# Last context rows by DMA to 32 partitions each, first loads and products in another order, the second pair normalised on GpSimd

## The chip, the cores and the metric

One Trainium2 chip, one of its cores. The time is the device time of the whole kernel in microseconds. The kernel is written in Bass: each engine has an instruction stream of its own, and the streams meet only at semaphores (`wait_ge`, `then_inc`).

## The reference

The input is x [32, 32, 256], that is 32 batches of 32 tokens, and a context [32, 257, 256] with 257 keys for each batch. All is float32. There are three layers, each with a residual:

```python
x = x + xattn(layernorm(x), ctx, ctx)      # q = n Wq^T + bq, k = c Wk^T + bk, v = c Wv^T + bv; softmax(q k^T) v
x = x + favor(layernorm(x))                # 16 heads of 64, 128 random features, causal linear attention, Wo
x = x + ffn(layernorm(x))                  # activations and weights quantised, 256 -> 1024 -> GELU -> 256
```

The change lies in the first layer alone, the cross-attention. The softmax has no scale and runs over 257 keys: 256 and a last one.

## The kernel before

The 1,024 tokens are eight groups of 128 (NG = 8): a group g holds four batches (BG = 4) of 32 tokens (T = 32), batch b of the group on partitions 32b to 32b + 31. PSUM has eight banks, b0 to b7.

**The first layer.** The kernel forms m = Wq Wk^T once (`m_mm`, lines 1117 to 1122) and a bias u and a row v1 from bq, bk (`bias_u`, `bias_v1`). Two groups make a pair j. For a pair: layernorm statistics (`stats(0, ...)` on VectorE, L711 to L716), the reciprocal root on GpSimd (`x_rstd(j)`, L333), normalisation on VectorE (`x_norm(g)`, L721, into `xn`, a ring of four groups), transposes on TensorE (`xT(j)`, L1151), a split of the result into a high part (ScalarE, L463) and a low part (VectorE, L735), and the products with m (`qk(j)`, L1166 to L1174), copied to `qkT` by ScalarE (L479). `t_bias(j)` (L742, L749) is a scalar per token for the softmax bias.

Then the loop over iterations i = 0 to 8, written out by hand in the same manner on each engine. Iteration i does for group i: `scores(i)` (L1186, from the loaded transposed context cT), the row maximum and bias (`softmax_bias`, L787 to L789), exp (L487), the transposes of the probabilities (`pTt`, L1197), their copy (`pTc`), and `avm` (L1218), the product with the context cn for keys 0 to 255. The last key is added by VectorE: `avc(g)` (L798) computes av = cl[g] * prob[:, 256] + b4, where `cl[:, g, :]` must hold in each partition the last context row of that partition's batch. For group i - 1 the iteration does `avTt`, `wv` (the product with Wv), the residual `x1` (L804), the statistics of the second layernorm and `x2_norm` (L721), and for groups i - 2 and i - 3 the transposes `nT` and `values`, which belong to the second layer. TensorE works through this strictly in the order written, VectorE likewise.

**How cl comes about before.** VectorE zeroes a tile `clc` (L754). ScalarE's queue waits for that and loads the last rows into partitions 0, 32, 64 and 96 of it (lines 542 to 545, four loads of 8 KB). VectorE makes `spread`, a 128 x 128 matrix of zeros and ones out of the identity (L760). TensorE multiplies: `last_keys(j)` (L1209), one product with 512 columns for two groups, writes each row to 32 partitions of a PSUM bank, and ScalarE copies the bank to `cl` (`clcopy(j)`). last_keys(0), (1) stand behind scores(0), last_keys(2) and (3) in iteration 1.

**The loads.** Apart from five kinds on ScalarE's queue (xwq, bq, bk, clc, bvb) all loads are issued by SP in the order of lines 285 to 309, with one queue. cT and cn have three buffers each, so load g waits for the scores or the avm of group g - 3. x comes in three parts: groups 0 and 1, groups 2 and 3, groups 4 to 7.

**What sets the order on GpSimd.** `x_rstd(0)`, `x_rstd(1)`, then a wait for ln_out[0] = 4 (that is, x_norm(3) on VectorE), sc_bias and xwv; then the split of xwv (L354, L357), `add_bias` for groups 0 to 2, and x_rstd(2). After that a loop with rstd of the second layernorm for each group; x_rstd(3) is at its g = 1.

Behind iteration 8 come the projections, features and causal attention of the second layer and the third layer. The change doesn't touch them.

Of the kernel before, what the change touches and what calls it, by code (L numbers as in the profile page):

```python
# [49 lines left out]
def build(nc, x, ctx, ctxT, xWq, bq, xWk, bk, xWvT, bv, aWq, aWk, aWv, aWo, Wf, w1T, w2T,  # L50
          ident_d, mask_d, seq_d, out):
    with ExitStack() as stack:
# [24 lines left out]
        clc = Region(keep.at).take("clc", [P, NG, D])  # L77
# [75 lines left out]
        spread = z.take("spread", [P, P])  # L153
# [27 lines left out]
        def last_bank(j):  # L181
            return (b2[:], b0[:], b2[:], b6)[j]

# [25 lines left out]
        ld_x = [sem(f"ld_x{i}") for i in range(3)]  # L209
        ld_cl, cl_zero, cl_sel, cl_mm, cl_cp = sem("ld_cl"), sem("cl_zero"), sem("cl_sel"), sem("cl_mm"), sem("cl_cp")  # L210
# [51 lines left out]
        def _(sp):  # L262
# [21 lines left out]

            load_x(0, 0, 2)
            load_weight(xwk, xWk, ld_m)
            sp.dma_start(ident[:], ident_d).then_inc(ld_ident, 16)
            load_cT(0)
            load_x(1, 2, 4)
            load_cn(0)  # L290
            load_weight(xwv, xWvT, ld_xwv)
            load_cT(1)
            load_x(2, 4, NG)
            load_cn(1)
            load_cT(2)
            load_weight(wv_raw, aWv, ld_wv)
            load_cn(2)
            for g in range(3, 5):
                load_cT(g)
                load_cn(g)  # L300
# [27 lines left out]
        def _(pool):  # L328
# [22 lines left out]
            pool.wait_ge(ln_out[0], 4)  # L351
# [9 lines left out]
            x_rstd(2)  # L361
# [17 lines left out]
            for g in range(NG):  # L379
                rstd(1, g)  # L380
                if g == 1:
                    x_rstd(3)
                if g < 4:
                    pool.wait_ge(ln_out[1], g + 1)
                if g == 0:
                    add_bias(3)
                if 2 <= g < 4:
                    add_bias(2 * g)
                    add_bias(2 * g + 1)
                if g == 4 or g == 5:  # L390
                    split_quad(0, g - 4)
# [69 lines left out]
        def _(act):  # L461
# [51 lines left out]
            def clcopy(j):  # L513
                act.wait_ge(cl_mm, j + 1)
                copy(cl[:, 2 * j:2 * j + 2, :], last_bank(j)).then_inc(cl_cp, 1)

# [25 lines left out]
            last = ctx[:, 2 * P, :].rearrange("(g b) d -> b g d", b=BG)  # L542
            act.wait_ge(cl_zero, 1)
            for b in range(BG):
                act.dma_start(clc[T * b:T * b + 1], last[b:b + 1]).then_inc(ld_cl, 16)
# [5 lines left out]
            for i in range(NG + 1):  # L551
                if 0 <= i - 1:
                    avT(i - 1)
# [10 lines left out]
                if i == 0:  # L564
                    clcopy(0)
                if i == 1:
                    clcopy(2)
                if i < NG:
                    pTc(i)
                if i == 0:  # L570
                    xT(1)
                    clcopy(1)
                    qk(1)
                if i == 1:
                    clcopy(3)
# [116 lines left out]
        def _(dve):  # L692
# [52 lines left out]
            def t_bias(j):  # L745
# [8 lines left out]
            nc.vector.memset(clc[:], 0.0).then_inc(cl_zero, 1)  # L754
# [4 lines left out]
            dve.wait_ge(ld_ident, 16)  # L759
            nc.vector.tensor_copy(spread[:].rearrange("p (b t) -> p b t", t=T),  # L760
                                  ident[:].rearrange("p (b t) -> p b t", t=T)[:, :, 0:1].broadcast_to([P, BG, T])
                                  ).then_inc(cl_sel, 1)
# [11 lines left out]
            dve.wait_ge(ld_x[1], 16)  # L774
            stats(0, 2, 4)
# [16 lines left out]
            def avc(g):  # L792
# [3 lines left out]
                if g % 2 == 0:  # L796
                    dve.wait_ge(cl_cp, g // 2 + 1)
# [67 lines left out]
            for i in range(NG + 1):  # L865
                if i == 2:
                    avT(i - 1)
                if i < NG:
                    softmax_bias(i)
                if 0 <= i - 1 and i != 2:  # L870
                    avT(i - 1)
                if 0 <= i - 2:
                    nT(i - 2)
                if i == 0:
                    x_norm(2)
                    x_norm(3)
# [5 lines left out]
                if i == 2:  # L882
                    stats(0, 6, 8)
# [8 lines left out]
                if i == 0:  # L892
                    xT(1)
                if i < NG:
                    avc(i)
                if i == 0:
                    t_bias(1)
                    dve.wait_ge(ld_x[2], 16)
                    stats(0, 4, 6)
                if i == 1:  # L900
                    x_norm(4)
                    x_norm(5)
# [200 lines left out]
        def _(pe):  # L1103
# [96 lines left out]
            def last_keys(j):  # L1200
                if j == 0:
                    pe.wait_ge(ld_cl, 16 * BG)
                    pe.wait_ge(cl_sel, 1)
                    pe.wait_ge(u_cp, 1)
                if j == 2:
                    pe.wait_ge(cl_cp, 1)
                if j == 3:
                    pe.wait_ge(qk_cp, 4)
                pe.matmul(last_bank(j), spread[:], clc[:, 2 * j:2 * j + 2, :], start=True, stop=True).then_inc(cl_mm, 1)  # L1209

# [19 lines left out]
            def wv(g):  # L1230
                pe.wait_ge(avT_h, g + 1)
                if g == 0:
                    pe.wait_ge(split1, 3)
                    pe.wait_ge(cl_cp, 2)
# [19 lines left out]
            def values(g, hh):  # L1254
                pe.wait_ge(nT_h, g + 1)
                if g == 0:
                    pe.wait_ge(wv_h, hh + 1)
                    pe.wait_ge(cl_cp, 3 + hh)
# [27 lines left out]

            xT(0)
            bias_v1()
# [3 lines left out]
            for i in range(NG + 1):  # L1292
                if i < NG:
                    scores(i)
                if i == 0:
                    last_keys(0)
                    last_keys(1)
# [7 lines left out]
                if i == 1:  # L1305
                    last_keys(2)
# [4 lines left out]
                if i == 1:  # L1311
                    last_keys(3)
# [6 lines left out]
                if i == 0:  # L1319
                    xT(1)  # L1320
# [4 lines left out]
                if i == 0:  # L1325
                    qk(1)
# [253 lines left out]
```

## Time and profile before

| | us |
|---|---|
| median of 3 runs | 253.53 (253.51 to 253.79) |
| the profiled execution | 253.28 |
| its span in the trace | 251.5 |
| TensorE busy | 239.7 (95% of the span) |
| VectorE busy | 187.6 (75%) |
| ScalarE busy | 146.5 (58%) |
| GpSimd busy | 101.6 (40%) |
| DMA | 26.83 MB, mean 107 GB/s |

The times at the left of a row are microseconds from the start of the span. PE is TensorE (PEld its weight loads), DVE VectorE, ACT ScalarE, POOL GpSimd, SP the engine that issues most loads; SPq and ACTq are their queues. A busy share is an average over the whole span; the first layer takes roughly the first 75 us. The granted TensorE clock was full throughout.

### The profile page before, as it was taken

How to read it: one execution, taken by the hardware profiler on the slowest of the kernel's cores; microseconds unless marked ns; L12 is line 12 of the kernel's file. 1: busy time of each engine (PE TensorE's matmuls, PEld its weight loads, DVE VectorE, ACT ScalarE, POOL GpSimd, SP SyncE). 2: the span in 40 equal slices, each digit the busy share in tenths (PEclk: the TensorE clock that was granted, in tenths of full speed). 3: DMA queues.
4: the chain of work that ended last, by engine and by line, in shares of the span. 5: the costliest groups of instructions: out<-in, count | busy, mean ns of one | idle time of the engine just before them, and what ended most of it. 6: DMA issues, size and time to landing. Idle time of an engine off the chain costs nothing.

```text
span 251.5 us, 6988 instructions
## 1 busy us (share of the span) xinstructions
PE 239.7 (95%) x2722; PEld 188.8 (75%) x2728; DVE 187.6 (75%) x476; ACT 146.5 (58%) x284; POOL 101.6 (40%) x139
## 2 busy tenths in 40 slices
PE   7998889999999999999999999999999989999984
PEld 7854556777788778787777878777789978888863
DVE  5577888666742685777888888775688979999994
ACT  0554454534446888567656766765647257787772
POOL 2063113342202558344674578726720024444430
PEclk9999999999999999999999999999999999999999
DMA  7999999990079001100110000000000000000001
GB/s 189 357 390 404 398 395 393 344 390 33 1 252 330 4 0 46 44 3 1 44 44 3 1 3 3 3 0 3 4 3 3 4 0 3 21 23 21 22 26 63
DMA packets 15377, 26.83 MB, mean 107 GB/s; under 512 B 1232, under 2 KB 8688, under 8 KB 15344
## 3 DMA queue, kind: packets, MB, share of 16 engines
q1 hardware_dynamic: 14576, 25.96, 28.9%
q8 instruction: 22, 0.36, 0.6%
q10 hardware_dynamic: 768, 0.43, 0.6%
q14 instruction: 11, 0.09, 0.1%
HBM read 25.33 MB, written 1.05 MB: 105 GB/s over the span
## 4 chain that ended last, share of the span: by engine, by line
PE 63%; DVE 18%; issue 6%; POOL 5%; ACT 4%; DMA 2%; SPq 0%; DVEq 0%; POOLq 0%; ACTq 0%
PE b L1346 11%; PE b L1106 7%; PE b L1390 6%; PE b L1108 6%; PE b L1107 6%; PE b L1365 4%; PE b L1267 3%; PE b L1270 2%; PE b L1263 2%; DMA xwk<-in_xWk 2%; PE b L1520 2%; DVE yT_lo L980 2%; DVE xn L742 2%; PE b L1218 2%; PE b L1186 2%
## 5 line engine op out<-in xcount | busy, mean ns | idle before, releaser
L852 DVE TENSOR_TENSOR x_lo<-b,x_hi 128x512 fp32r<-128x512 f32 x32 | 21.7, 688 | 16.8 <-ACT x_hi L463 16.7
L600 ACT ACTIVATE phi<-b 128x512 f32<-128x512 f32 x48 | 26.0, 597 | 11.3 <-PE b L1346 11.3
L403 POOL TENSOR_TENSOR sq_lo<-sq_sum,sq_hi 128x512 fp32r<-128x512 f32 x16 | 20.6, 1287 | 25.8 <-ACT sq_hi L463 25.8
L345 POOL TENSOR_TENSOR lnr<-lnv,mh 128x1 f32<-128x1 f32 x16 | 8.8, 552 | 54.9 <-DVE lnv L716 54.7
L521 ACT ACTIVATE sq<-b 128x512 f32<-128x512 f32 x32 | 19.3, 603 | 18.1 <-PE b L1108 18.1
L397 POOL TENSOR_TENSOR sq_sum<-sq,sq 128x512 f32<-128x512 f32 x16 | 20.7, 1293 | 21.6 <-ACT sq L521 21.6
L1106 PE MATMUL b<-nT_lo,wp_hi 128*128 128x512 f32 x64 | 26.8, 418 | 0.1
L1108 PE MATMUL b<-nT_hi,wp_hi 128*128 128x512 f32 x64 | 25.0, 391 | 0.0
L1107 PE MATMUL b<-nT_hi,wp_lo 128*128 128x512 f32 x64 | 25.0, 390 | 0.0
L926 DVE TENSOR_TENSOR smk<-b,mask 64x512 f32<-64x512 f32 x32 | 22.0, 688 | 2.9 <-PE b L1365 1.2
L1390 PEld LDWEIGHTS b<-va,smk 128*64 128x64 f32 x512 | 17.5, 137 | 7.5 <-issue 7.1
L1390 PE MATMUL b<-va,smk 128*64 128x65 f32 x512 | 21.0, 226 | 1.3 <-DVE y L948 0.2
L463 ACT ACTIVATE x_hi<-b 128x512 fp32r<-128x512 f32 x32 | 19.2, 600 | 0.0
L1106 PE MATMUL b<-wo_lo,yT_hi 128*128 128x256 f32 x64 | 18.8, 294 | 0.0
L1108 PE MATMUL b<-wo_hi,yT_hi 128*128 128x256 f32 x64 | 18.0, 281 | 0.0
L1107 PE MATMUL b<-wo_hi,yT_lo 128*128 128x256 f32 x64 | 18.0, 281 | 0.0
L1106 PEld LDWEIGHTS b<-nT_lo,wp_hi 128*128 128x128 f32 x64 | 12.0, 187 | 4.1 <-issue 1.3
L463 ACT ACTIVATE va<-b 128x512 f32<-128x512 f32 x16 | 9.6, 598 | 8.5 <-PE b L1270 8.5
L948 DVE TENSOR_TENSOR y<-b,rden 128x256 f32<-128x256 f32 x32 | 13.6, 424 | 1.1
L1108 PEld LDWEIGHTS b<-nT_hi,wp_hi 128*128 128x128 f32 x64 | 12.0, 188 | 2.8
L1107 PEld LDWEIGHTS b<-nT_hi,wp_lo 128*128 128x128 f32 x64 | 12.0, 188 | 2.0
L1365 PE MATMUL b<-phi,phi 128*64 128x64 f32 x384 | 13.2, 222 | 0.1
(180 smaller groups left out, 615.9 us busy)
## 6 DMA issues: line engine op xcount, KB each, us to landing
cT<-in_ctxT SPq DMA_DIRECT2D x8, 1028.0 KB, 14.0
cn<-in_ctx SPq DMA_DIRECT2D x8, 1024.0 KB, 14.7
wv_raw<-in_aWv SPq DMA_DIRECT2D x1, 1024.0 KB, 13.8
wp_raw<-in_aWq SPq DMA_DIRECT2D x4, 256.0 KB, 4.0
wp_raw<-in_aWk SPq DMA_DIRECT2D x4, 256.0 KB, 4.2
w_raw<-in_w2T SPq DMA_DIRECT2D x1, 1024.0 KB, 5.4
wo<-in_aWo SPq DMA_DIRECT2D x1, 1024.0 KB, 7.9
w_raw<-in_w1T SPq DMA_DIRECT2D x1, 1024.0 KB, 5.0
```

The costliest lines, as they stand in the source:

```text
L397: nc.gpsimd.tensor_tensor(sq_sum[:], sq[0][:], sq[1][:], ALU.add).then_inc(sq_a, 1)
L403: nc.gpsimd.tensor_tensor(sq_lo[n % 2][:], sq_sum[:], sq_hi[n % 2][:].bitcast(F32), ALU.subtract).then_inc(sq_l, 1)
L463: return nc.scalar.activation(dst, src, ACT.Copy)
L600: nc.scalar.activation(phi(n, a)[:], feature_bank(a), ACT.Exp).then_inc(f_exp, 1)
L852: nc.vector.tensor_tensor(x_lo[n % 2][r][:], proj_bank(n, r), x_hi[n % 2][r][:].bitcast(F32), ALU.subtract).then_inc(x_l, 1)
L926: nc.vector.tensor_tensor(smk[u % 2][keys, :, b, :], score_bank(u)[keys].rearrange("p (g n) -> p g n", n=PT), mask[keys].rearrange("p (a n ...
L1106: pe.matmul(acc, l_hi, r_lo, start=first, stop=False)
L1107: pe.matmul(acc, l_lo, r_hi, start=False, stop=False)
L1108: return pe.matmul(acc, l_hi, r_hi, start=False, stop=last)
L1346: mm = pe.matmul(feature_bank(a), w[rows], v[rows, :], start=(k == 0), stop=(k == len(terms) - 1))
L1365: mm = pe.matmul(score_bank(u)[PT * b:PT * (b + 1), (a * HALF + g) * PT:(a * HALF + g + 1) * PT], phi(2 * j + 1, head)[:, at], phi(2 * j, ...
L1390: mm = pe.matmul(value_bank(v)[PT * b:PT * (b + 1), g * VW:(g + 1) * VW], smk[u % 2][:, a * HALF + g, b, :], va[:, HALF * h + g, head, :], ...
```

## The change

1. The tiles `clc` and `spread`, the memset, the copy, the four products `last_keys` and the four copies `clcopy` go. SP loads `cl` itself: for each of the four batches b one load to the 32 partitions 32b to 32b + 31, with a source that repeats one row 32 times; once for groups 0 and 1 (`load_last(0, 0, 2)`) and once for groups 2 to 7 (`load_last(1, 2, NG)`). `avc(0)` and `avc(2)` wait for these loads.
2. SP's order: xwk before x of the first pair; x of the second pair before cT(0); x of groups 4, 5 behind cn(1); x of groups 6, 7 behind cn(2) and the second load_last, as a load with its own semaphore.
3. GpSimd normalises groups 2 and 3 in the place where it waited for VectorE to do so. x_rstd(2) and x_rstd(3) stand in its loop at g = 0 and 1.
4. VectorE: stats of the second pair directly behind x_norm(1); xT(1) before inverse_sum(0); avT(0) ahead of softmax_bias(1); stats(0, 4, 6) in iteration 1, x_norm(4), x_norm(5) in iteration 2, stats(0, 6, 8) in iteration 2 behind a wait for the new load.
5. TensorE: bias_v1 before xT(0); xT(1) and four warming products behind scores(0), qk(1) before avm(0). ScalarE: xT(1) first in iteration 0.

```diff
@@ loads, SP
+            def load_last(n, g0, g1):
+                last = ctx[BG * g0:BG * g1, 2 * P, :].rearrange("(g b) d -> b g d", b=BG)
+                for b in range(BG):
+                    sp.dma_start(cl[T * b:T * (b + 1), g0:g1, :], last[b:b + 1].broadcast_to([T, g1 - g0, D])
+                                 ).then_inc(ld_cl[n], 16)
+
+            load_weight(xwk, xWk, ld_m)
             load_x(0, 0, 2)
-            load_weight(xwk, xWk, ld_m)
             sp.dma_start(ident[:], ident_d).then_inc(ld_ident, 16)
+            load_x(1, 2, 4)
             load_cT(0)
-            load_x(1, 2, 4)
             load_cn(0)
+            load_last(0, 0, 2)
             load_weight(xwv, xWvT, ld_xwv)
             load_cT(1)
-            load_x(2, 4, NG)
             load_cn(1)
+            load_x(2, 4, 6)
             load_cT(2)
             load_weight(wv_raw, aWv, ld_wv)
             load_cn(2)
+            load_last(1, 2, NG)
+            load_x(3, 6, NG)
             for g in range(3, 5):
@@ GpSimd
-            pool.wait_ge(ln_out[0], 4)
+            for g in range(2, 4):
+                pool.wait_ge(ln_rstd[0], 2)
+                nc.gpsimd.tensor_scalar(xn[:, g, :], res[:, g, :], lnm[:, 0, g, 0:1], lnr[:, 0, g:g + 1],
+                                        ALU.subtract, ALU.mult).then_inc(ln_out[0], 1)
...
-            x_rstd(2)
...
-                if g == 1:
-                    x_rstd(3)
+                if g < 2:
+                    x_rstd(g + 2)
@@ ScalarE
-            last = ctx[:, 2 * P, :].rearrange("(g b) d -> b g d", b=BG)
-            act.wait_ge(cl_zero, 1)
-            for b in range(BG):
-                act.dma_start(clc[T * b:T * b + 1], last[b:b + 1]).then_inc(ld_cl, 16)
...
+                if i == 0:
+                    xT(1)
...
-                if i == 0:
-                    clcopy(0)
-                if i == 1:
-                    clcopy(2)
                 if i < NG:
                     pTc(i)
                 if i == 0:
-                    xT(1)
-                    clcopy(1)
                     qk(1)
-                if i == 1:
-                    clcopy(3)
@@ VectorE
-            nc.vector.memset(clc[:], 0.0).then_inc(cl_zero, 1)
...
-            dve.wait_ge(ld_ident, 16)
-            nc.vector.tensor_copy(spread[:].rearrange("p (b t) -> p b t", t=T),
-                                  ident[:].rearrange("p (b t) -> p b t", t=T)[:, :, 0:1].broadcast_to([P, BG, T])
-                                  ).then_inc(cl_sel, 1)
+            dve.wait_ge(ld_x[1], 16)
+            stats(0, 2, 4)
...
             t_bias(0)
-            dve.wait_ge(ld_x[1], 16)
-            stats(0, 2, 4)
...
-                if g % 2 == 0:
-                    dve.wait_ge(cl_cp, g // 2 + 1)
+                if g == 0 or g == 2:
+                    dve.wait_ge(ld_cl[g // 2], 16 * BG)
...
-                if i == 2:
+                if i == 1 or i == 2:
                     avT(i - 1)
                 if i < NG:
                     softmax_bias(i)
-                if 0 <= i - 1 and i != 2:
+                if i == 2:
+                    x_norm(4)
+                    x_norm(5)
+                if i >= 3:
                     avT(i - 1)
...
                 if i == 0:
-                    x_norm(2)
-                    x_norm(3)
+                    xT(1)
...
                 if i == 2:
+                    dve.wait_ge(ld_x[3], 16)
                     stats(0, 6, 8)
...
-                if i == 0:
-                    xT(1)
                 if i < NG:
                     avc(i)
                 if i == 0:
                     t_bias(1)
+                if i == 1:
                     dve.wait_ge(ld_x[2], 16)
                     stats(0, 4, 6)
-                if i == 1:
-                    x_norm(4)
-                    x_norm(5)
@@ TensorE
+            bias_v1()
             xT(0)
-            bias_v1()
             bias_u()
...
                 if i == 0:
-                    last_keys(0)
-                    last_keys(1)
+                    xT(1)
+                    warm(4)
...
-                if i == 1:
-                    last_keys(2)
...
-                if i == 1:
-                    last_keys(3)
...
                 if i == 0:
-                    xT(1)
+                    qk(1)
                 if 0 <= i - 2:
                     values(i - 2, 0)
                 if i < NG:
                     avm(i)
-                if i == 0:
-                    qk(1)
```

## Rows read from the trace of the kernel before

**Rows 1.** The page's slices: what the DMA engines moved, 40 equal slices.

```profile
GB/s 189 357 390 404 398 395 393 344 390 33 1 252 330 4 0 46 44 3 1 44 44 3 1 3 3 3 0 3 4 3 3 4 0 3 21 23 21 22 26 63
```

**Rows 2.** The chain of waits: shares by engine, then pieces (start, us, what).

```profile
PE 63%; DVE 18%; issue 6%; POOL 5%; ACT 4%; DMA 2%; SPq 0%; DVEq 0%; POOLq 0%; ACTq 0%
...
1.21 4.93 DMA xwk<-in_xWk
...
13.43 1.91 PE b L1209 x4
```

**Rows 3.** The timeline from the start: start, us, instruction, idle before it.

```profile
3.99 0.75 DVE L711 BATCH_NORM_STATS2 lns<-res 128x6 f32<-128x256 f32 x2 [0.84 <-DMA res<-in_x]
...
6.12 0.73 DVE L721 TENSOR_SCALAR xn<-res,lnm,lnr 128x256 f32<-128x256 f32 x2 [0.89 <-POOL lnr L333]
...
7.19 1.28 ACT L463 ACT_TABLE_LOAD   x1 [7.19 <-issue]
...
8.48 0.60 ACT L463 ACTIVATE m_hi<-b 128x512 fp32r<-128x512 f32 x1
...
12.18 1.25 PE L1186 MATMUL b<-cT,qkT 128*32 128x257 f32 x16
```

**Rows 4.** The timeline: the scores of group 2.

```profile
25.12 1.05 PE L1186 MATMUL b<-cT,qkT 128*32 128x257 f32 x16
```

**Rows 5.** Loads cn2, cT3, cn3: issue, and time to landing.

```profile
L272 SPq DMA_DIRECT2D cn<-in_ctx x1: 599/599/599, 14.1 to 14.1; - x1
...
DMA to landing us min/median/max: 15.8/15.8/15.8
...
L266 SPq DMA_DIRECT2D cT<-in_ctxT x1: 2936/2936/2936, 14.8 to 14.8; - x1
...
DMA to landing us min/median/max: 17.8/17.8/17.8
...
L272 SPq DMA_DIRECT2D cn<-in_ctx x1: 2972/2972/2972, 17.8 to 17.8; - x1
...
DMA to landing us min/median/max: 17.5/17.5/17.5
```

**Rows 6.** The timeline from 29 to 34 us.

```profile
29.66 0.73 DVE L711 BATCH_NORM_STATS2 lns<-res 128x6 f32<-128x256 f32 x2
...
32.62 1.07 PE L1186 MATMUL b<-cT,qkT 128*32 128x257 f32 x16 [0.70 <-DMA cT<-in_ctxT]
...
33.17 0.47 DVE L798 SCALAR_TENSOR_TENSOR av<-cl,prob,b 128x256 f32<-128x256 f32 x1
...
33.70 0.44 PE L1227 MATMUL b<-ident,av 128*128 128x128 f32 x2
```

**Rows 7.** Group 4: issue and landing of cT4, and the scores that read it.

```profile
L266 SPq DMA_DIRECT2D cT<-in_ctxT x1: 4178/4178/4178, 20.8 to 20.8; - x1
...
DMA to landing us min/median/max: 17.1/17.1/17.1
...
40.95 1.05 PE L1186 MATMUL b<-cT,qkT 128*32 128x257 f32 x16
```

**Rows 8.** Busy time by stage; columns: stretch, length, PE, PEld, DVE, ACT, POOL, clock, DMA share, GB/s.

```profile
35.00:40.00 5.00, 5.00 (x30) 4.13 (x30) 3.83 (x15) 2.18 (x6) 0.73 (x2) 1.00 1.04 397
...
60.00:70.00 10.00, 10.00 (x83) 6.65 (x83) 6.93 (x21) 3.46 (x9) 3.26 (x6) 1.00 0.00 1
```

**Rows 9.** DMA in five stretches: 13-32, ScalarE's queue 10-11, 73-77, 44.5-46.5, 45-45.5 us.

```profile
DMA packets 3066, 7.54 MB, mean 397 GB/s; under 512 B 125, under 2 KB 709, under 8 KB 3064
...
q10 hardware_dynamic: 81, 0.07, 22.1%
...
DMA packets 1382, 1.39 MB, mean 348 GB/s; under 512 B 24, under 2 KB 1382, under 8 KB 1382
...
DMA packets 391, 0.59 MB, mean 293 GB/s; under 512 B 93, under 2 KB 273, under 8 KB 391
...
DMA packets 72, 0.12 MB, mean 234 GB/s; under 512 B 11, under 2 KB 47, under 8 KB 72
```

More of the change, by code:

```diff
@@ L76, in build @@
         wp_raw = keep.take("wp_raw", [P, 2, DC, 2 * P])
-        clc = Region(keep.at).take("clc", [P, NG, D])
         w1q = keep.take("w1q", [P, DC, HID], BF16)
@@ L152, in build @@
         av = z.take("av", [P, D])
-        spread = z.take("spread", [P, P])
         feat = z.take("feat", [P, 2, NF])
@@ L179, in build @@
         b4, b5, b6, b7 = b45[:, 0, :], b45[:, 1, :], b67[:, 0, :], b67[:, 1, :]
-        def last_bank(j):
-            return (b2[:], b0[:], b2[:], b6)[j]
         def qk_bank(j, m):
@@ L206, in phi @@
             return phi_01[n % 2][a] if a < 2 else phi_23[n // 2 % 2][n % 2][a - 2]
-        ld_x = [sem(f"ld_x{i}") for i in range(3)]
-        ld_cl, cl_zero, cl_sel, cl_mm, cl_cp = sem("ld_cl"), sem("cl_zero"), sem("cl_sel"), sem("cl_mm"), sem("cl_cp")
+        ld_x = [sem(f"ld_x{i}") for i in range(4)]
+        ld_cl = [sem(f"ld_cl{i}") for i in range(2)]
         ld_m, ld_bq, ld_bk, ld_ident, ld_bv = (sem(n) for n in ("ld_m", "ld_bq", "ld_bk", "ld_ident", "ld_bv"))
@@ L511, in vcopy @@
                      ).then_inc(v_cp, 1)
-            def clcopy(j):
-                act.wait_ge(cl_mm, j + 1)
-                copy(cl[:, 2 * j:2 * j + 2, :], last_bank(j)).then_inc(cl_cp, 1)
             def squares(n, r):
@@ L1198, in pTt @@
                 mm.then_inc(pT_mm, 1)
[L1200 to L1209, printed above, removed]
             def avm(g):
@@ L1233, in wv @@
                     pe.wait_ge(split1, 3)
-                    pe.wait_ge(cl_cp, 2)
                 if g >= 1:
@@ L1257, in values @@
                     pe.wait_ge(wv_h, hh + 1)
-                    pe.wait_ge(cl_cp, 3 + hh)
                 if g >= 1:
```

## The prediction

> **What bounds the kernel now.** I read the page's slices first. The loads run without a pause from 6 us to 50 us: 344 to 404 GB/s in each of those slices and next to nothing for most of the time after 60 [rows 1]. So any byte that is added to the front of that stream delays every later load, and the question is where a compute engine waits for one. The chain of waits puts only 2% of the span down to DMA and 63% to TensorE [rows 2], which suggests that the loads don't matter. It is a share of the whole span; the stage that is changed has to be read by itself.
>
> The landings answer it. Loads on SP's queue land in the order of issue: cn2 at 14.1 + 15.8 = 29.9 us, cT3 at 14.8 + 17.8 = 32.6, cn3 at 17.8 + 17.5 = 35.3 [rows 5]. The scores of group 3 start at 32.62, after TensorE has stood idle 0.70 us for exactly that cT3 [rows 6]. At the same time VectorE comes to the same point along its own chain: stats(0,6,8) from 29.66, x1(1), stats, the rstd on GpSimd, x2_norm(1), then avc(2) at 33.17, and TensorE's avTt(2) follows at 33.70 [rows 6]. Two chains tie there, one of loads, one of VectorE. After it the loads have slack: cT4 lands at 20.8 + 17.1 = 37.9 and is first read at 40.95 [rows 7]. From 35 us TensorE is the bound: 5.00 of 5 us busy in 35 to 40, 10.00 of 10 in 60 to 70 [rows 8]. So whatever moves the tie at 33.7 moves the end by as much: nothing behind it changes, and every engine follows in its old order.
>
> **The change part by part: before 25 us.** Removed are the four products of last_keys with `spread`, with their four copies on ScalarE, a memset and a copy on VectorE. In the chain the products stand with 1.91 us at 13.43 [rows 2], though they lie beside the first softmax, and two more before 23.5 us. xT(1) and four warming products take that place. I count at most 2 us of gain there.
>
> Against it stands the order of the first loads. xwk and x0 change places. xwk now lands where x0 did, before 3.99, and x0 where xwk did, at 1.21 + 4.93 = 6.14 [rows 2, 3]. The products of m start 2 us earlier. ScalarE could only copy m_hi at 8.48, as its table load ran at 7.19, behind six issues of which four waited for the zeroed tile [rows 3]; with these gone it copies as soon as the products end. But xn needs 3.99 to 6.85, 2.9 us from the landing [rows 3], so now it is there at 9.1 instead of 6.85. Then VectorE computes stats(0,2,4), 1.2 us, before m_lo and xT_lo, for which qk(0) waits. The scores of group 0 then begin near 12.5 instead of 12.18 [rows 3]. Bounds for this step: 1 us lost, 0.5 us gained. GpSimd's two normalisations (no row of this operation at this place; between 0.4 and 0.8 us each, as the two on VectorE take 0.73 together [rows 3]) end near 12.5 and lie beside the scores of group 0; ahead of them on GpSimd waits nothing, behind them the split of xwv, which is late only after 16 us. All in all the compute side reaches group 2 about 1 us earlier, between 0 and 2.
>
> What is it worth? The scores of group 2 run at 25.12 [rows 4] and their operand is a load of the same stream, with as many bytes ahead of it as before (256 KB of last rows come in, 256 KB of x go behind it). So is the load of wv_raw. Behind this come cn2, cT3 and x3, all later than VectorE or TensorE need them. The gain before 25 us is therefore waited away, and I cost it at nothing. It would be worth up to 2 us if the loads were not late.
>
> **The change part by part: the loads.** clc took 32 KB. cl takes a copy of each row for each of 32 partitions: 4 x 64 KB for groups 0 and 1, 4 x 192 KB for groups 2 to 7, 1,024 KB together, in 1,024 packets of 1 KB. And the wait of VectorE moves. Before, x of groups 4 to 7 landed near 18 us. Now x of groups 6 and 7 is a load of its own, behind cn2 and behind the 768 KB, and stats(0,6,8) waits for it in iteration 2, ahead of x1(1).
>
> First by place in the stream, as if all bytes moved at one rate. Ahead of the last byte of x3 now stands all that stood ahead of the last byte of cT3, without cT3's own 1,028 KB and the 32 KB of clc, with the new 1,024 KB: 36 KB less, 0.1 us. So x3 lands where cT3 did, at 32.5. cT3 follows 1,028 KB later, where cn3 did, at 35.2 [rows 5].
>
> VectorE arrives at stats(0,6,8) by 29.66 or earlier and stands until 32.5. From there to avc(2) the same instructions take 33.17 - 29.66 = 3.51 us [rows 6], so avc(2) starts at 36.0 and ends 0.47 later; behind the waiting instruction are queued x1(1), stats(1), x2_norm(1), avc(2), wv_lo and xT(2), and TensorE waits for the av of it. TensorE's own chain: scores(3) from 35.2, 1.07 us, so 36.3. avTt(2) then starts at 36.5 or 36.6 instead of 33.70: 2.85 us later. The two waits lie side by side again and are paid once.
>
> Second the rate. The stream moved 397 GB/s from 13 to 32 us [rows 9], at which the new 1,024 KB (1.049 MB) cost 2.64 us; that is in the sum above. No load of the kernel before has this form (a quarter of the partitions, one row read 32 times). Reading one row again and again is not slow by itself: bvb, 128 such copies, ran on the other queue at 10 to 11 us with 22.1% of 16 us for 81 packets, 44 ns each [rows 9]. Packets of 1 KB to all partitions went at 348 GB/s [rows 9]: 3.01 us, 0.37 more. The only loads to 32 partitions are those of feat, 16 KB each, which pass with the mask and others from 44.5 to 46.5 us, where the mean is 293 GB/s: 3.58 us, 0.94 more; in the slowest half microsecond of it, 234 GB/s [rows 9]: 4.48 us, 1.84 more. I take 293, the row that has such loads in it, and keep 397 and 234 as the ends. The far end is twice the price of the 1 KB packets: 2 x 3.01 = 6.0 us, 3.4 more.
>
> [...]
>
> SP issues eight more DMAs. Issue to landing of cT3 is 17.8 us [rows 5], so SP is far ahead of the stream and its issuing is hidden. It would cost only if the lead fell to nothing.
>
> **Sum.** 2.85 + 0.94 = 3.8 us later at avTt(2). The profiled execution was 253.28 us (span 251.5), so it becomes 257.1; on the median of 253.53 the forecast is 257.3. Later parts give nothing back: buffers come free, and loads start, as much later as the compute does, and x1 of groups 2 on, res and bvb have their old order.
>
> **Rivals.** [...] (B) *The waits are shorter.* The first stream has a gap (189 GB/s in the first slice [rows 1]) which the earlier x1 fills, or packets overlap well: delta 1.5 to 2.8, 255.0 to 256.4, middle 256.0. For it: half a microsecond won at the start moves every landing. (C) *Faster.* If x3 landed before VectorE wants it, and cT3 before TensorE does, the products removed would count: up to 1.91 us and 0.9 us of the second pair, 253.5 - 2 = 251.5. It decides at one point: x3 on chip by about 29 us. That needs the 768 KB ahead of it to be nearly free, against a stream of 397 GB/s. (D) *No change*: the loads cost about the 1 to 2 us that the front gains, which needs both that front to be kept through the loads' wait and B's cheap loads. The tie at 33.7 us speaks against it.
>
> **How the numbers follow.** Forecast (delta 2.9 to 4.6) 0.52; A 0.25; B 0.15; C 0.05; D 0.03. The range reaches from the middle of B to beyond the middle of A, 256.0 to 259.2, and leaves about 2 in 10 out. A difference of 0.2% (0.5 us) is about what a measurement of this kernel can tell from no change. Faster by more: C, 0.05. Within: D, 0.03. Slower: the rest, 0.92.
>
> **What would show it.** In the profile after: x3 (the fourth load of res) lands near 33.4 us and stats(0,6,8) on VectorE stands idle before it some 3 to 4 us, released by DMA; cT3 lands near 36 and TensorE waits for it at scores(3); avTt(2) starts near 37.5; no L1209 work; the table load on ScalarE near 3 us; scores(0) near 12.5; from avTt(2) to the end the same 217 to 218 us as before. Wrong it would be if VectorE finds x3 landed, if the packets of the new loads take less than 40 ns each, or if the stretch behind 37 us got shorter.

## The result, and the profile after

The changed kernel takes 265.41 us (median of 4 runs, 261.75 to 266.27) against 253.52 before: ratio 1.0389, 95% interval 1.0276 to 1.0502, slower. Two of the four runs (266.27 and 265.72 us) count as slow; here and below a median is over all runs of a kernel, and a ratio with its interval over the fast ones alone (for the changed kernel 265.10 and 261.75 us). The prediction was 257.3 in a range of 256.0 to 259.2, so the direction was right, and the loss, 9.9 us by those two runs and 11.9 by the median, was 2.6 to 3.1 times the forecast 3.8. The profiled execution took 265.1 us, its span is 263.3 where it was 251.5: 11.8 us more.

| start, us | before | after | later by |
|---|---|---|---|
| scores of group 0 | 12.18 | 12.24 | 0.06 |
| scores of group 2 | 25.12 | 26.73 | 1.6 |
| scores of group 3 | 32.62 | 42.74 | 10.1 |
| avTt(2) | 33.70 | 44.61 | 10.9 |
| avTt(7) | 70.18 | 81.36 | 11.2 |
| end of the span | 251.5 | 263.3 | 11.8 |

All but 0.9 us arises before avTt(2), where the prediction put it. First the page after: TensorE's granted clock, how busy the DMA engines were, what they moved (against [rows 1]), and the shares of the chain (against [rows 2]).

```profile
PEclk9999575999999999999999999999999999999999
DMA  6999999999005910110011000000000000010001
GB/s 190 345 337 399 255 274 396 383 358 340 22 0 178 341 42 0 44 42 2 1 42 42 2 4 0 2 2 2 4 2 2 2 1 2 3 37 22 21 22 62
...
PE 55%; DVE 13%; SPq 10%; DMA 7%; issue 5%; POOL 5%; ACT 3%; DVEq 0%; POOLq 0%; ACTq 0%
```

The slices from 26.3 to 39.5 us move 255 and 274 GB/s where the kernel before moved 398 and 395 [rows 1], though the DMA engines are 90% busy or more in both. Two finer stretches of the same trace, 30 to 32 and 32 to 34 us:

```profile
DMA packets 385, 0.40 MB, mean 199 GB/s; under 512 B 27, under 2 KB 354, under 8 KB 385
...
q1 hardware_dynamic: 385, 0.40, 114.3%
...
DMA packets 325, 0.33 MB, mean 167 GB/s; under 512 B 23, under 2 KB 311, under 8 KB 325
...
q1 hardware_dynamic: 325, 0.33, 117.8%
```

That is the 768 KB of last rows passing: 167 to 199 GB/s, below the 293 on which the sum rested and below the 234 of its high end [rows 9]. The last figure of the q1 lines is the share of 16 engines' time: a packet of any kind takes 95 and 116 ns on average there (1.143 x 32 us / 385, 1.178 x 32 us / 325), where the 1 KB packets to all partitions took 49 ns (1,382 of them in 4 us [rows 9], with a share of 104.8%). That is two times as long and more. The landings after, in the form of [rows 5], are cn2, the fourth load of x, and cT3; the last line is SP's issuing of the four narrow loads between cn2 and x:

```profile
L267 SPq DMA_DIRECT2D cn<-in_ctx x1: 472/472/472, 15.1 to 15.1; - x1
...
DMA to landing us min/median/max: 20.5/20.5/20.5
...
L275 SPq DMA_DIRECT2D res<-in_x x1: 1938/1938/1938, 25.3 to 25.3; - x1
...
DMA to landing us min/median/max: 14.8/14.8/14.8
...
L261 SPq DMA_DIRECT2D cT<-in_ctxT x1: 1242/1242/1242, 27.3 to 27.3; - x1
...
DMA to landing us min/median/max: 15.4/15.4/15.4
...
15.57 9.69 SPq L283 DMA_DIRECT2D cl<-in_ctx  x4
```

x lands at 40.1 (forecast 33.4), cT3 at 42.7 (forecast near 36). And cn2, which stands ahead of the last rows in the queue, lands at 15.1 + 20.5 = 35.6 instead of 29.9. Part of these 5.7 us comes from the first four narrow loads, which stand ahead of it: e14 below, where nothing is issued behind cn2 until it has landed, has it at 31.9. The other 3.7 us are the work of loads that were issued after it.

The chain puts 10% of the span down to SP's queue, and the four loads of the 768 KB take 9.69 us to issue (the last line above). SP's issuing is still not what the stream waits for: the DMA engines are 90% busy or more in each slice from 6.6 to 66 us, and cT3 lands 15.4 us after its issue began. That part of the prediction holds.

The timeline shows who waits, as in [rows 6]:

```profile
26.73 1.94 PE L1172 MATMUL b<-cT,qkT 128*32 128x257 f32 x16 [1.59 <-DMA cT<-in_ctxT]
...
40.13 0.75 DVE L703 BATCH_NORM_STATS2 lns<-res 128x6 f32<-128x256 f32 x2 [6.94 <-DMA res<-in_x]
...
42.74 1.94 PE L1172 MATMUL b<-cT,qkT 128*32 128x257 f32 x16 [5.74 <-DMA cT<-in_ctxT]
...
43.65 0.47 DVE L785 SCALAR_TENSOR_TENSOR av<-cl,prob,b 128x256 f32<-128x256 f32 x1
...
44.61 0.69 PE L1202 MATMUL b<-ident,av 128*128 128x128 f32 x2
```

The scores of group 2 already wait 1.59 us for cT2. The prediction had as many bytes ahead of cT2 as before, but 256 KB of them are now narrow; with the same bytes in wide loads (e1 below) these scores start at 25.34. This 1.4 us does not reach avTt(2) by itself, as VectorE then stands still for x anyway.

From x to avc(2) VectorE takes 3.52 us, as before (3.51). The scores of group 3 take 1.94 us instead of 1.07, and with that TensorE, not VectorE, is the last to reach avTt(2). The reason is in the stretches of busy time (columns as in [rows 8]):

```profile
25.00:30.00 5.00, 3.37 (x25) 1.54 (x22) 2.13 (x8) 0.62 (x2) 1.66 (x3) 0.60 1.06 331
...
35.00:40.00 5.00, 2.00 (x18) 0.53 (x17) 0.00 (x0) 2.03 (x3) 0.00 (x0) 0.84 1.05 327
...
40.00:45.00 5.00, 2.26 (x18) 0.98 (x19) 4.03 (x13) 0.00 (x0) 1.23 (x2) 0.50 1.03 398
```

The granted clock is 0.50 of full where the kernel before has 1.00, after TensorE has stood idle for 5.74 us. The scores of group 3 are 0.87 us longer by it. Less than that reaches avTt(2): VectorE's av would have let it start 0.53 us after avc(2) as before, at 44.18, and it starts at 44.61, so 0.43 us. To avTt(3) it costs another 0.26 us; the clock is back between 46 and 47 us (0.75 granted in that microsecond, 1.00 in the next).

### The profile page after: what moved, and what is told of

It is laid out like the page before. It is cut to its first block, busy times and chain, and to the rows that moved or that the text cites. A ratio compares the mean times of both kernels' runs of the same rounds, so it can differ in the third digit from the quotient of the medians.

```text
span 263.3 us, 6992 instructions
## 1 busy us (share of the span) xinstructions
PE 243.6 (93%) x2728; PEld 191.9 (73%) x2728; DVE 184.9 (70%) x472; ACT 144.7 (55%) x280; POOL 104.2 (40%) x141
## 3 DMA queue, kind: packets, MB, share of 16 engines
HBM read 26.35 MB, written 1.05 MB: 104 GB/s over the span
## 4 chain that ended last, share of the span: by engine, by line
PE 55%; DVE 13%; SPq 10%; DMA 7%; issue 5%; POOL 5%; ACT 3%; DVEq 0%; POOLq 0%; ACTq 0%
PE b L1313 10%; PE b L1092 7%; PE b L1357 6%; DMA cT<-in_ctxT 6%; PE b L1093 6%; PE b L1094 6%; SPq L283 5%; PE b L1332 4%; PE b L1236 2%; PE b L1243 2%; PE b L1240 2%; DVE yT_lo L966 2%; SPq L275 2%; SPq L278 2%; PE b L1172 1%
## 5 line engine op out<-in xcount | busy, mean ns | idle before, releaser
L1172 PE MATMUL b<-cT,qkT 128*32 128x257 f32 x128 | 10.4, 446 | 8.5 <-DMA cT<-in_ctxT 8.5
L703 DVE BATCH_NORM_STATS2 lns<-res 128x6 f32<-128x256 f32 x23 | 9.4, 423 | 12.3 <-DMA res<-in_x 11.7
L469 ACT ACTIVATE avT_hi<-b 128x256 fp32r<-128x256 f32 x8 | 3.1, 384 | 24.8 <-PE b L1202 24.8
## 6 DMA issues: line engine op xcount, KB each, us to landing
cn<-in_ctx SPq DMA_DIRECT2D x8, 1024.0 KB, 15.4
res<-in_x SPq DMA_DIRECT2D x4, 256.0 KB, 10.0
wp_raw<-in_aWq SPq DMA_DIRECT2D x4, 256.0 KB, 4.1
wp_raw<-in_aWk SPq DMA_DIRECT2D x4, 256.0 KB, 4.1
```

The costliest lines, as they stand in the source:

```text
L469: return nc.scalar.activation(dst, src, ACT.Copy)
```

## The experiments

The first theory (N) was that loads to few partitions are slow, its rival (R) that reading one row from all engines is. "Narrow" are loads to 32 partitions, "wide" to 128.

**e1: the same bytes, wide.** One load for each load_last.

```diff
-                for b in range(BG):
-                    sp.dma_start(cl[T * b:T * (b + 1), g0:g1, :], last[b:b + 1].broadcast_to([T, g1 - g0, D])
-                                 ).then_inc(ld_cl[n], 16)
+                sp.dma_start(cl[:, g0:g1, :], last[0:1].broadcast_to([P, g1 - g0, D])).then_inc(ld_cl[n], 16)
```

> The changed kernel with each load of last rows as one load to 128 partitions of the first batch's row, as many bytes and packets of 1 KB, all from repeated rows (so batches 1 to 3 of a group get another batch's last row). Theory N: the loads now cost what their bytes cost, 2.6 to 3.0 us in all; time 256.2 to 257.2, avTt(2) near 36.9, no drop of TensorE's clock. Theory R: no better than the changed kernel, 262 to 266.

258.07 us, ratio 1.0176 (1.0156 to 1.0196). The trace:

```profile
33.55 0.75 DVE L701 BATCH_NORM_STATS2 lns<-res 128x6 f32<-128x256 f32 x2 [2.24 <-DMA res<-in_x]
...
36.22 1.07 PE L1170 MATMUL b<-cT,qkT 128*32 128x257 f32 x16 [1.61 <-DMA cT<-in_ctxT]
...
37.61 0.44 PE L1200 MATMUL b<-ident,av 128*128 128x128 f32 x2 [0.32 <-DVE av L783]
```

x at 33.5, cT3 at 36.2, avTt(2) at 37.61. The prediction named 33.4, 36 and 37.5, so its mechanism with the places in the queue holds. That the size agrees as well is luck: its 3.8 us contain 0.94 for narrow loads, and its own terms for a wide load in 1 KB packets are 2.85 + 0.37 = 3.2, against 3.9 measured. What I expected of this run was missed by a little, too: 258.07 is above 256.2 to 257.2, avTt(2) is 0.7 us behind 36.9, and the clock did drop (granted 0.50 from 30 to 32 us, 0.65 from 32 to 34).

**e2: narrow, but from distinct rows.**

```diff
-                    sp.dma_start(cl[T * b:T * (b + 1), g0:g1, :], last[b:b + 1].broadcast_to([T, g1 - g0, D])
+                    sp.dma_start(cl[T * b:T * (b + 1), g0:g1, :], rows[T * b:T * (b + 1), :, 0, :]
                                  ).then_inc(ld_cl[n], 16)
```

> The changed kernel with the same 32-partition loads, but from distinct context rows of 1 KB each (so the last key's values are wrong rows). Theory N: still 262 to 266. Theory R: 256 to 257.5. [...]

264.27 us, ratio 1.0452 (1.0405 to 1.0499), cT3 at 41.5:

```profile
41.48 1.94 PE L1173 MATMUL b<-cT,qkT 128*32 128x257 f32 x16 [5.85 <-DMA cT<-in_ctxT]
```

With e1 this rules R out: 128 copies of one row pass at nearly the stream's rate (376 GB/s from 28 to 33 us of e1), distinct rows to 32 partitions don't (205 GB/s in the same stretch of e2).

**e11 and e12: larger pieces; 64 partitions.** e11 reads `rows[T * b:T * (b + 1)]` of rows that lie together; e12 makes two loads, to `cl[2 * T * b:2 * T * (b + 1)]`.

> The changed kernel, the narrow loads from context rows that lie together, so 6 KB (2 KB for the first pair) in one piece for each partition in place of 1 KB packets (the last key's values are wrong rows). If being narrow is the cause: still 261 to 266. If the number of small packets to few partitions is: 256 to 258.5.

> The changed kernel with two loads to 64 partitions each in place of four to 32, bytes and 1 KB packets as before (half of the batches get another's row). [...] If the share of an engine (2, 4 or 8 partitions) is what counts: about half of the extra, 259 to 261.

e11: 265.11 us, 1.0477 (1.0438 to 1.0516), scores(3) at 40.26. e12: 262.96, 1.0363 (1.0332 to 1.0393), scores(3) at 40.54; that is above the 259 to 261 expected if the share of an engine counts. So it is not the number of small packets, and 64 partitions in a row are about as dear as 32 (262.96 against 265.41 us).

**e3, e4: the rest of the change without the megabyte.** e3 puts clc, spread, the products (in the place of `warm(4)`) and the copies back and keeps all else. e4 keeps only a small load:

```diff
-                for b in range(BG):
...
+                sp.dma_start(cl[:, 0:1, :], last[0:1, 0:1].broadcast_to([P, 1, D])).then_inc(ld_cl[n], 16)
...
-            load_last(1, 2, NG)
```

> The changed kernel with cl made by the four products and copies of the kernel before, all the rest of the change kept. Both theories: the stream carries no extra megabyte, but x of groups 6 and 7 still lies behind cn2, 256 KB ahead of cT3 as before; time 253.0 to 254.3, that is, nothing or nearly nothing from the other order of loads and products, as the scores of group 3 still wait for cT3 at 32.6.

> The changed kernel with a single load of 128 KB in place of the megabyte: every group uses the same last row, so the last key's values of most batches are another batch's. It shows what the change would be if the last rows cost nothing. cT3 lands at about 32.3. Theory (before 25 us nothing counts, the loads do): 252.0 to 253.6, with avTt(2) at 33.0 to 33.8. Rival of the prediction (the early gain counts in full): 251 to 251.6.

e3: 254.00 us, 1.0029 (1.0012 to 1.0045). e4: 255.84, 1.0084 (1.0053 to 1.0116), outside both ranges: without products and without loads it is slower than before. Its trace:

```profile
20.00:25.00 5.00, 3.71 (x32) 2.26 (x36) 3.44 (x13) 0.95 (x3) 0.57 (x1) 0.84 1.01 402
...
25.00:30.00 5.00, 3.91 (x29) 2.53 (x22) 3.75 (x15) 2.16 (x5) 1.39 (x2) 0.82 1.05 394
...
24.25 1.96 PE L1169 MATMUL b<-cT,qkT 128*32 128x257 f32 x16
...
27.28 0.42 DVE L765 TENSOR_TENSOR avT_lo<-b,avT_hi 128x256 fp32r<-128x256 f32 x1 [1.11 <-ACT avT_hi L466]
...
28.38 0.73 DVE L710 TENSOR_SCALAR xn<-res,lnm,lnr 128x256 f32<-128x256 f32 x2
...
34.68 0.44 PE L1199 MATMUL b<-ident,av 128*128 128x128 f32 x2 [0.92 <-DVE av L782]
```

and the same place on VectorE in the kernel before:

```profile
25.77 0.74 DVE L721 TENSOR_SCALAR xn<-res,lnm,lnr 128x256 f32<-128x256 f32 x2
...
27.00 0.42 DVE L781 TENSOR_TENSOR avT_lo<-b,avT_hi 128x256 fp32r<-128x256 f32 x1 [0.49 <-ACT avT_hi L463]
```

avTt(2) comes at 34.68, 1.0 us later than before, and it waits there for VectorE, not for cT3. Two things add up to that. The first is the clock: the scores of group 2 start 0.87 us earlier than before, but TensorE is granted 0.84 and 0.82 of its clock, they take 1.96 us instead of 1.05, and VectorE gets to avT(1) 0.28 us later than before. The second is VectorE's new order: x_norm(4) and x_norm(5) stood at 25.77, ahead of an idle gap, and now stand behind avT(1), so that stats(0, 6, 8) starts 3.36 us after avT(1) (30.64) instead of 2.66 (29.66). That is the other 0.7 us.

e3 shows the second part without the first. Its clock is full from 15 to 45 us, stats(0, 6, 8) starts at 31.30, 3.75 us after avT(1), and avTt(2) at 35.34, again behind VectorE (the profiled execution took 255.02 us, the longest of eight). The total is in the expected range, but not for the expected reason, a wait of scores(3) for cT3: they start at 33.38 and wait for no load. So the early part of the change gains nothing, as costed, but not because a load takes it back.

What made the clock fall in e4 is not shown. TensorE is 3.71 of 5 us busy from 20 to 25 us there, and 3.77 in the kernel before at a full clock; e3 has a full clock from 25 to 30 us with 3.29. A further 1.2 us of e4's span arise behind 71 us; I did not trace them.

**e8: the loads alone.** The kernel before with `load_last(0, 0, 2)` behind cn(0), `load_last(1, 2, NG)` behind cn(2), and products, copies, clc and spread gone.

> The kernel before with one part of the change alone: cl by the eight loads at the same places of SP's queue, products, copies, clc and spread gone; all else in its old order. x of groups 4 to 7 stays ahead of cn1. Theory (loads are all of it): cT3 lands at 42 to 43 as in the changed kernel, 262 to 266. If the new order of loads and products had a good part in the loss: 257 to 260.

263.64 us, 1.0372 (1.0333 to 1.0411), inside the range of the theory, with cT3 a little earlier than it said (scores(3) at 40.34). The loads alone are the loss.

**e7: x ahead of the last rows** (`load_x(3, 6, NG)` before `load_last(1, 2, NG)`).

> The changed kernel with x of groups 6 and 7 ahead of the 768 KB of last rows. VectorE's wait at stats(0, 6, 8) should fall from 6.9 us to 1 or less. If the two waits lie side by side and cT3's is as long (42.7 against 40.1 us + the VectorE chain of 3.5), the end moves little: avc(2) is then bound by the last rows themselves, near 38 to 40, and the scores of group 3 by cT3 near 42.7, so 263 to 265. Rival (the wait for x is what counts): 257 to 259.

263.28 us, 1.0344 (1.028 to 1.0408), as the first theory had it. Three waits stand side by side at this point. The one for x has shrunk from 6.94 to 1.16 us, avc(2) waits 1.27 us for the last rows, and the one for cT3 is as long as it was and alone sets avTt(2), at 42.04:

```profile
33.11 0.75 DVE L703 BATCH_NORM_STATS2 lns<-res 128x6 f32<-128x256 f32 x2 [1.16 <-DMA res<-in_x]
...
37.99 0.48 DVE L785 SCALAR_TENSOR_TENSOR av<-cl,prob,b 128x256 f32<-128x256 f32 x1 [1.27 <-DMA cl<-in_ctx]
...
40.17 1.94 PE L1172 MATMUL b<-cT,qkT 128*32 128x257 f32 x16 [6.05 <-DMA cT<-in_ctxT]
```

**e15: spread.** x first, then the last rows of groups 2 and 3 only, those of the other pairs behind cn(3) and cn(4).

```diff
-            load_last(1, 2, NG)
             load_x(3, 6, NG)
+            load_last(1, 2, 4)
             for g in range(3, 5):
                 load_cT(g)
                 load_cn(g)
+                load_last(g - 1, 2 * g - 2, 2 * g)
```

> The changed kernel with x of groups 6 and 7 behind cn2, then only the last rows of groups 2 and 3 (256 KB, narrow), those of groups 4 and 5 behind cn3 and of 6 and 7 behind cn4, where the loads had 3 us of slack. Theory (what counts is what stands ahead of cT3): cT3 lands near 35.5 to 37, and the later narrow loads are hidden in the slack; 256 to 259. Rival (every narrow load pushes the end, as the slack of 3 us is used up): 261 to 265.

259.12 us, 1.0184 (1.0134 to 1.0234), just above the expected 256 to 259, with cT3 at 36.58 as expected and avTt(2) at 38.45:

```profile
36.58 1.94 PE L1173 MATMUL b<-cT,qkT 128*32 128x257 f32 x16 [2.68 <-DMA cT<-in_ctxT]
...
41.06 1.05 PE L1244 MATMUL b<-wv_hi,nT_lo 128*128 128x512 f32 x2
```

What stands ahead of cT3 is what counts; the later narrow loads are hidden. avTt(3) does follow 9.7 us after avTt(2), where it was 8.4, but no engine waits for a load in between: the granted clock is 0.50 from 37 to 41 us, and the products take longer (1.05 us for a pair that takes 0.62 in the kernel before). e7, with no narrow load behind cT3, has the same 9.6 us. From avTt(3) to avTt(7) e15 takes 28.07 us, the kernel before 28.05. So in e15 the scores of group 3 are 0.9 us longer and the way from avTt(2) to avTt(3) 1.3 us, both at the lower clock.

**The loads by themselves: e5, e6, e9, e10, e13.** These are the kernel before with loads added, in groups, each group waited for. e5 has single forms at the end of the kernel; the other four set 768 KB between wide loads.

> The kernel before, with loads of 768 KB added behind the last store, one form after the other, each waited for: wide is one load to 128 partitions, narrow is four loads to 32; apart reads distinct rows of 1 KB, repeated reads one row over and over (narrow repeated is the form of the change), close reads 6 KB in one piece for each partition. Each form runs twice. Theory N (narrow writes are slow): wide apart and wide repeated take about 1.5 + 2.3 = 3.8 us from issue to landing, narrow apart and narrow repeated both 8 us or more. Theory R (reading one row from all engines is slow): wide repeated and narrow repeated both 8 us or more, narrow apart 4 to 5. Theory both: only narrow repeated is at 8 or more. My estimate from the trace of the changed kernel: 768 KB at the 167 GB/s seen there is 4.7 us, and the cT3 behind it landed some 7.5 us later than its place in the stream gave.

> By themselves the four narrow loads took 5.7 to 6.1 us for 768 KB and the wide one 5.0 to 5.5, so being narrow alone costs under 1.1 us; between other loads it cost 6 us more. Here, behind the last store of the kernel before, with no compute at all: a load like cn (1 MB, 128 partitions), then 768 KB of last rows in one form, then a load like cT (1 MB), all issued at once, for eight groups: wide, narrow (0, 1, 2, 3), narrow in the order 0, 2, 1, 3, two loads to 64 partitions, narrow with distinct rows, narrow with pieces of 6 KB, wide, narrow. Theory S (narrow loads and the wide ones around them clash in the stream of DMA engines): wide group 2.9 MB at 390 GB/s and 2 us, about 9.3 us; narrow 12 to 15 us, and the load like cn in front lands later too. Theory C (the clash is with the compute engines' accesses): narrow within 1.5 us of wide. [...]

> In the quiet of the kernel's end the narrow loads between two wide ones were not slower than the wide one (11.7 to 11.9 us a group against 11.2 and 10.7). So something that was there in the first layer was missing. Here the same groups (a load like cn, 768 KB narrow or wide, a load like cT) run from about 58 us on, where the DMA engines are idle but TensorE is busy 10 of 10 us and the other engines work too; order narrow, wide, narrow. The kernel's later loads wait behind them, so only the landings count. Theory C (the clash needs compute beside it): narrow groups 15 us or more, wide 10 to 11. Theory D (it needs a deep queue): narrow within 1.5 us of wide.

> At the kernel's end with no compute, but with a deep queue as in the first layer: cT, cn, cT, cn (4.2 MB), then 768 KB narrow or wide, then 256 KB of x and a cT, all issued at once; order narrow, wide, narrow, wide. Theory D (deep queue): narrow groups 5 us or more longer than wide ones, and the last cn ahead of the narrow loads lands late too, as cn2 did in the changed kernel (35.6 against 29.9 us). Theory C: narrow within 1.5 us of wide, about 20 us each.

> As the groups with a deep quiet queue (narrow 21.9 and 21.4 us, wide 19.0), but SP waits for the four wide loads to land before it issues the 768 KB. Theory M (narrow loads are dear where they mix with wide ones ahead that some engines have not finished): the difference of narrow to wide falls from 2.7 us to 1 us or less. [...]

In e5 the start of each issue is the end of the form before it (start, us of issuing); L337 is wide apart, L343 narrow apart, L348 wide repeated, L354 narrow repeated:

```profile
251.30 0.68 SPq L337 DMA_DIRECT2D scr<-in_ctx  x1
256.32 2.55 SPq L343 DMA_DIRECT2D scr<-in_ctx  x4
262.42 0.40 SPq L348 DMA_DIRECT2D scr<-in_ctx  x1
267.95 1.80 SPq L354 DMA_DIRECT2D scr<-in_ctx  x4
273.64 0.35 SPq L359 DMA_DIRECT2D scr<-in_ctx  x1
```

From distinct rows the narrow form takes 6.1 us and the wide one 5.0; from repeated rows it is 5.7 and 5.5. So by themselves they differ by 0.2 to 1.1 us, and in that stands SP's issuing of four loads instead of one (2.55 and 1.80 us instead of 0.68 and 0.40). N and R both expected 8 us or more of some form.

| 768 KB set | narrow group, us | wide group, us | narrow dearer by |
|---|---|---|---|
| e5: alone, repeated rows | 5.7, 6.0 | 5.5, 5.4 | 0.2 to 0.6 |
| e6: one wide load ahead, quiet | 11.9, 12.1 | 11.2, 10.7 | 0.7 to 1.4 |
| e9: the same, amid the kernel's work | 12.4, 13.3 | 10.9 | 1.5 to 2.4 |
| e10: four wide loads ahead, quiet | 21.5, 21.4 | 19.0 | 2.4 to 2.5 |
| e13: the four landed first (from the issue of the 768 KB) | 9.7, 9.8 | 10.2 | -0.5 to -0.4 |

The rows behind the last two lines. In e10 a group is taken from its first cn to that of the next group, narrow from 252.31 and wide from 273.81:

```profile
252.31 0.47 SPq L336 DMA_DIRECT2D s_cn<-in_ctx  x1
...
254.09 5.80 SPq L336 DMA_DIRECT2D scr<-in_ctx  x4
...
273.81 0.47 SPq L336 DMA_DIRECT2D s_cn<-in_ctx  x1
...
292.76 0.47 SPq L336 DMA_DIRECT2D s_cn<-in_ctx  x1
```

and e13, from the issue of the 768 KB (narrow at 264.94, wide at 287.81) to the next group's first cn, which is issued 0.4 us after the group has landed in either form:

```profile
264.94 1.78 SPq L336 DMA_DIRECT2D scr<-in_ctx  x4
...
274.68 0.47 SPq L336 DMA_DIRECT2D s_cn<-in_ctx  x1
...
287.81 0.37 SPq L336 DMA_DIRECT2D scr<-in_ctx  x1
...
298.05 0.47 SPq L336 DMA_DIRECT2D s_cn<-in_ctx  x1
```

In e6 the order 0, 2, 1, 3 took 11.7 us, two loads to 64 partitions 12.5, distinct rows 12.6, pieces of 6 KB 12.0. At the kernel's end the surcharge depends on what is still under way in the queue ahead (0.7 to 1.4 us behind one wide load, 2.4 to 2.5 behind four), and is gone when that has landed (-0.5 to -0.4). (The 21.9 us that the expectation for e13 names is the first group of e10 counted from its first cT; from cn to cn, as the others, it is 21.5.)

Of the theories, M holds in e13: it wanted a difference of 1 us or less, and the narrow groups are 0.4 to 0.5 us shorter than the wide one. D has the direction in e10 but not the size, 2.4 to 2.5 us where it wanted 5 or more. e9 decided nothing: its narrow groups, 12.4 and 13.3 us, are below the 15 of theory C, and 1.5 to 2.4 us dearer than the wide one where theory D wanted less than 1.5. Nor does the surcharge follow TensorE's work there: the first narrow group (12.4 us) ran with TensorE busy 12.00 of 12 us, the dearer one (13.3) with 7.98 of 13.4.

**e14: drained in the kernel.** `sp.wait_ge(ld_cn[2], 16)` ahead of `load_last(1, 2, NG)`.

> The changed kernel, where SP waits for cn2 to have landed before it issues the 768 KB; that costs an idle gap of the DMA engines of about 2 us, but nothing mixes with the wide loads ahead. Theory M: cn2 lands at 31 to 32 in place of 35.6 and the total is no worse than the changed kernel's though a gap was added, 260 to 264. [...]

264.61 us, 1.0433 (1.0367 to 1.0499), just above the 260 to 264 of theory M; this interval and the changed kernel's overlap, so the time does not rule the theory out. The wait tears a hole of some 2 us into the stream (the slices of 20 to 45 us, 0.625 us each), and still x and cT3 arrive when they did:

```profile
GB/s 392 371 393 394 413 416 414 400 400 397 403 396 400 367 223 157 118 69 13 0 64 233 166 277 208 190 152 267 304 340 383 416 391 403 400 393 390 414 414 418
...
40.13 0.75 DVE L704 BATCH_NORM_STATS2 lns<-res 128x6 f32<-128x256 f32 x2 [7.38 <-DMA res<-in_x]
...
42.71 1.94 PE L1173 MATMUL b<-cT,qkT 128*32 128x257 f32 x16 [7.78 <-DMA cT<-in_ctxT]
```

cn2 landed at 16.2 + 15.7 = 31.9 in place of 35.6, as theory M had it. So what the wait saves the hole takes back, and the drained narrow loads still run at 152 to 277 GB/s here. Nor are they as cheap as in e13: from the issue of the 768 KB to the landing of the cT behind them it is 9.3 us there (264.94 to 267.25 + 7.0) and 10.8 us here (31.89 to 42.7), with the same bytes between. The "free once drained" of e13 holds for the quiet end of the kernel and not for this place.

## Why the prediction was wrong

*The place that binds: right.* Both waits appeared where they were named (stats(0,6,8) and scores(3)), VectorE's 3.5 us between x and avc(2) repeated, and avTt(2) to avTt(7) took 36.75 us where it had been 36.48. Nothing of the first 25 us came through either, but not only because the loads were late, as the prediction had it. It let VectorE arrive at stats(0,6,8) "by 29.66 or earlier"; where VectorE gets there without the narrow loads it is at 30.64 (e4), 31.30 (e3) and 31.31 (e1), 0.7 us of it because its own new order puts x_norm(4) and x_norm(5) into the chain. The wait for x covered this.

*The bytes by place: right in kind.* 2.85 us, 3.2 with the rate of 1 KB packets to all partitions; e1 measured 3.9. The 0.7 us between them I did not trace.

*The rate of narrow loads: the step that failed.* "I take 293, the row that has such loads in it, and keep 397 and 234 as the ends" gave 0.94 us. From e1 to the changed kernel, cT3 lands 6.5 us later and x 6.6 us later for the narrowness alone (the term in the sum was 0.94); in e2, e7, e8, e11 and e12 the scores of group 3 start 3.9 to 5.3 us later than in e1. The feat loads that gave the 293 are 32 KB each by the profile's list of DMA issues, not 16, so 128 KB in all, mixed with wide ones, and the last of them landed only at 40.0 + 8.1 = 48.1, behind the stretch that was read; a row with some such packets in it could not bound a megabyte of them. The far end of "twice the price" (3.4 us) came closest, and the range was cut short of it. The account of avTt(2)'s 10.9 us is then 3.9 for the bytes and packets as in e1, 6.6 for the narrowness, 0.4 for the clock.

*How dear narrow is: direction shown, size open.* The stream moves 167 to 199 GB/s where the narrow loads pass, packets take twice as long (95 and 116 ns against 49), and e12, with 64 partitions, is about as slow as the change. But no one rate for narrow loads gives both e5 (0.2 to 1.1 us dearer than wide) and the first layer (4 to 6.5 us). e10, scaled from 768 KB to 1,024, gives an estimate of 3.3 us of it. The rest is open: amid the kernel's work the narrow groups take longer than without it (12.4 and 13.3 us in e9 against 11.9 and 12.1 in e6, 10.8 in e14 against 9.3 in e13), but which part of that work does it is not shown, and no run has a deep queue and work beside it apart from the kernel itself. Nor is it shown why cn2, issued ahead of the 768 KB, lands at 35.6 us with them behind it and at 31.9 without. The middle of A, beyond which the forecast's range reaches, is a value that no run shows; the runs showed 0.2 to 1.1 us for 768 KB alone (e5) and x3 and cT3 6.6 and 6.5 us later in the first layer.

*TensorE's clock: not in the prediction at all.* 0.87 us at scores(3), of which 0.43 reach avTt(2), and 0.3 after it. The remaining 0.6 us, behind 81 us, I did not trace.

*The front.* x0 landed at 5.8 (6.1), xn was there at 8.7 (9.1), the table load ran at 2.7, scores(0) began at 12.24 (12.5). One size was off: GpSimd's two normalisations took 2.60 us together, not 0.8 to 1.6, and TensorE's weight loads for xT(1) waited 0.41 us for them:

```profile
10.73 2.60 POOL L357 TENSOR_SCALAR xn<-res,lnm,lnr 128x256 f32<-128x256 f32 x2
...
13.42 0.42 PEld L1137 LDWEIGHTS b<-ident,xn 128*128 128x128 f32 x4 [0.41 <-POOL xn L357]
```

## What to carry to other kernels

A product whose result is copied over partitions on an engine with time to spare was far cheaper here than a load that writes the same copies (254.00 us in e3 against 265.41), when the load goes into a stream on which the next stage waits: price every added byte at the point where the stream is next waited for, not by DMA's share of the chain. A load to a quarter or half of the partitions must not be priced alone or by its bytes (768 KB cost 0.2 to 1.1 us more than wide alone, and cT3 landed 6.5 us later than in e1): put it where nothing urgent stands behind it (e15 kept about half of the loss away by that). Waiting until nothing wide is under way made it free at the kernel's quiet end (e13: 9.7 and 9.8 us against 10.2) and gained nothing clear inside the kernel (e14: 264.61 us against 265.41). Taking work off TensorE in a stage that waits for something else gained nothing here (e4: 255.84 us, ratio 1.0084). And before an instruction is moved, look at whether it stands in its engine's idle time: the two normalisations did, and in their new place they cost 0.7 us.

## What the runs showed that I had not expected

The narrow loads delayed what was issued before them: cn2 landed at 35.6 us, and at 31.9 with nothing issued behind it. Reading one 1 KB row over and over in narrow loads costs about what distinct rows do in the full stream (265.41 against 264.27 us in e2, the intervals overlap). Added at the kernel's end, the same narrow 768 KB cost between 0.5 us less and 2.5 us more than wide, by what is under way ahead of it. A kernel with less work (e4) came out 0.84% slower. Where scores(3) ran at the lower clock, 0.50 granted, the cost behind avTt(2) varied: e11 and e12 both stood idle 5.4 us before it, and from avTt(2) to avTt(3) e11 took 1.0 us longer than the kernel before and e12 0.1.
